# A quarter of the token Gram matrix is mirrored on VectorE and DMA queues instead of computed

**Trace summary.** The page is one execution under the profiler, slowest core; times in us unless marked ns, Lnnn a source line. Parts: engine busy times, 40 slices in busy tenths (PEclk is TensorE's granted clock), DMA queues, the critical chain, the costliest instruction groups (busy, mean ns, idle before and its releaser), DMA issues.

```text
span 355.6 us, 6187 instructions; the slowest of 8 cores (354.6 to 355.6 us)
## 1 busy us (share of the span) xinstructions
PE 343.2 (97%) x2301; PEld 308.8 (87%) x2301; DVE 226.8 (64%) x593; ACT 180.0 (51%) x260; POOL 59.2 (17%) x56
## 2 busy tenths in 40 slices
PE   5799999999999999999999999999999999999996
PEld 4679989788898999888899999888899999888785
DVE  2576489988896886757748286645632635578543
ACT  1466762465776515336785312349865767234320
POOL 2300000330205410025120010031300100250050
PEclk9899999999999999999999998999999999999999
DMA  5320105565555352081154535052100000730281
GB/s 148 103 63 2 62 1 132 120 131 132 131 117 130 71 125 45 8 212 24 41 153 91 118 70 125 6 155 83 60 2 0 3 0 2 154 85 31 45 220 65
DMA packets 27630, 29.02 MB, mean 82 GB/s; under 512 B 7184, under 2 KB 20944, under 8 KB 27600
## 3 DMA queue, kind: packets, MB, share of 16 engines
q1 hardware_dynamic: 22912, 24.10, 27.8%
q10 hardware_dynamic: 4688, 4.53, 5.0%
HBM read 13.80 MB, written 2.23 MB: 45 GB/s over the span
## 4 chain that ended last, share of the span: by engine, by line
PE 86%; SPq 4%; DVE 3%; DMA 3%; ACT 2%; issue 1%; ACTq 1%; DVEq 0%
PE total L939 16%; PE total L894 13%; PE slot L820 8%; PE slot L821 8%; PE total L993 8%; PE slot L823 8%; PE slot L814 5%; PE slot L816 5%; PE slot L815 5%; SPq L347 4%; PE total L989 2%; DMA proj_b_rows<-in_L_conv_proj_b 2%; PE slot L904 2%; PE slot L961 1%; PE slot L963 1%; PE slot L867 1%
## 5 line engine op out<-in xcount | busy, mean ns | idle before, releaser
L894 PE MATMUL total<-e0T,values 128*128 128x128 f32 x512 | 62.9, 280 | 1.0 <-ACT values L534 0.5
L894 PEld LDWEIGHTS total<-e0T,values 128*128 128x128 f32 x512 | 61.2, 195 | 2.8 <-issue 0.8
L939 PEld LDWEIGHTS total<-x,e 128*128 128x128 f32 x512 | 59.7, 192 | 1.1
L939 PE MATMUL total<-x,e 128*128 128x128 f32 x512 | 60.2, 275 | 0.0
L1261 DVE TENSOR_REDUCE negmax<-slot 128x1 f32<-128x1024 f32 x32 | 38.9, 1221 | 18.9 <-PE slot L823 18.2
L554 ACT ACTIVATE e<-slot,negmax 128x1024 f32<-128x1024 f32 x32 | 35.6, 1113 | 25.3 <-DVE negmax L1261 16.0
L578 ACT ACTIVATE e<-slot 128x1024 f32<-128x1024 f32 x32 | 32.6, 1018 | 22.0 <-PE slot L823 21.0
L604 ACT ACTIVATE silu<-slot 128x512 f32<-128x512 f32 x32 | 19.2, 599 | 38.1 <-PE slot L816 35.9
L454 POOL TENSOR_TENSOR e0T<-e0T 128x512 f32<-128x512 f32 x16 | 21.4, 1359 | 101.2 <-DMA e0T<-combine_scratch 100.9
L580 ACT ACTIVATE e<-e 128x1024 f32<-128x1024 f32 x32 | 33.9, 1060 | 0.9
L1340 DVE TENSOR_TENSOR e0T<-silu,slot 128x512 f32<-128x512 f32 x32 | 21.9, 684 | 19.0 <-ACT silu L604 18.8
(11 more groups left out here) (175 smaller groups left out, 594.5 us busy)
## 6 DMA issues: line engine op xcount, KB each, us to landing
e0T<-blocks SPq DMA_DIRECT2D x160, 64.0 KB, 2.0
e0T<-combine_scratch SPq DMA_DIRECT2D x24, 256.0 KB, 6.5
image<-in_x SPq DMA_DIRECT2D x8, 256.0 KB, 3.9
imageT<-in_x_tokens SPq DMA_DIRECT2D x4, 512.0 KB, 4.5
e0T<-blocks ACTq DMA_DIRECT2D x32, 64.0 KB, 2.1
out<-tokens SPq DMA_DIRECT2D x8, 256.0 KB, 2.0
e0T<-combine_scratch ACTq DMA_DIRECT2D x8, 256.0 KB, 4.6
e<-in_L_ffn_W_gate SPq DMA_DIRECT2D x1, 256.0 KB, 4.4
```

What stands on the lines that cost most here:

```text
L894: last = eng.matmul(total[k][:, tile(j)].rearrange("p (a j) -> p a j", a=QUADS), values[:, m, :], exps[:, m], start=(m == 0), stop=(m == T ...
L939: last = eng.matmul(total[k][:, tile(j)], e1[:, t, tile(i)], x1[n % 2][:, t, :], start=(t == 0 and j == 0), stop=(t == T - 1 and j == TK - ...
```

**Timings so far.**

| | before |
|---|---|
| time, median of 3 runs | 359.04 us (358.43 to 362.27) |
| span of the profiled execution, slowest core | 355.6 us (cores 354.6 to 355.6) |
| mean granted TensorE clock of the cores | 0.990 to 0.995 |
| TensorE busy | 343.2 us, 97% |
| VectorE, ScalarE, GpSimd busy | 226.8, 180.0, 59.2 us |
| TensorE busy from 0 to 20 us | 13.90 us |
| TensorE busy from 20 to 340 us | 316.92 us (eight windows of 40 us, summed) |
| TensorE busy from 340 to 356 us | 12.43 us |

**Reference program.**

```python
h = group_norm(x, w, b).reshape(B, C, N)                       # N = 1024, C = 128
q, k, v = split(einsum('oc,bcn->bon', qkv_w, h) + qkv_b, 3)
attn = softmax(einsum('bcn,bcm->bnm', q, k) * C ** -0.5)
x = x + proj(einsum('bcm,bnm->bcn', v, attn))

t = to_tokens(x); l = layernorm(t)
xn = l / (norm(l) + 1e-12)
scores = einsum('bid,bjd->bij', xn, xn)                        # the Gram matrix, symmetric
weights = softmax(scores * scores)
t = t + einsum('bij,bjd->bid', weights, l)

l = layernorm(t)
probs = softmax(l @ router); top 2 of 8 experts
t = t + shared_expert(l) + sum_over_experts(combine * (silu(l @ W_gate) * (l @ W_up)) @ W_down)
```

**Modification.** Of the Gram matrix of each image, the quarter with rows in the tiles 4 to 7 and columns in the first half is no longer computed. Row tiles 0 to 3 are computed whole; row tiles 4 to 7 in their second half only, two of them in one slot (`gram_pair`). The missing quarter of the exponentials is the mirror of the quarter with rows in the tiles 0 to 3 and columns in the second half: VectorE turns it in 32x32 blocks (`turn_grid`), SyncE's queue issues 16 DMAs an image that move the blocks between partitions (`move_grid`), and ScalarE copies the result into `e1` and sums the rows of the copy (`read_turned_rows`). VectorE adds the two parts of those sums. The context products are called by half (`context`), so that the second half can run before the mirrored quarter has come. The order of all streams and of the slots' uses is new; the scratch for dynamic DMA is set to 1024.

```diff
+        turned_grid = sb("turned_grid", [P, QUADS, TK, TK, 32])
+        turned_rows = sb("turned_rows", [P, TK, QUADS, TK * 32])
...
-        e1_rows = sb("e1_rows", [P, 2, T])
+        e1_rows = sb("e1_rows", [P, 2, 2, T])
...
-        context_step = sem("context_step")
+        context_step = [sem(f"context_step{k}") for k in range(K)]
+        grid_done = sem("grid_done")
+        grid_moved = sem("grid_moved")
+        turned_done = sem("turned_done")
+        rows_added = sem("rows_added")
...
+            def move_grid(n, a):
+                if a == 0:
+                    eng.wait_ge(grid_done, TK * (n + 1))
+                    if n > 0:
+                        eng.wait_ge(turned_done, TK * n)
+                for c in range(QUADS):
+                    eng.dma_start(turned_rows[32 * c:32 * c + 32, :, a, :],
+                                  turned_grid[32 * a:32 * a + 32, c].rearrange("p i t j -> p i (t j)"))\
+                       .then_inc(grid_moved, 16)
...
             move_blocks(2, 0, 1)
-            move_blocks(2, 0, 0)
-            move_blocks(2, 0, 3)
             move_blocks(2, 0, 2)
+            move_grid(0, 0)
             load_tokens(2)
+            for i in range(1, 4):
+                move_grid(0, i)
+            move_blocks(2, 2, 1)
             move_blocks(2, 1, 0)
-            move_blocks(2, 1, 2)
             move_blocks(2, 1, 1)
             move_blocks(2, 1, 3)
             move_blocks(2, 2, 2)
+            move_blocks(2, 3, 3)
+            move_blocks(2, 3, 1)
             move_blocks(2, 3, 2)
-            move_blocks(2, 2, 1)
-            move_blocks(2, 3, 1)
             move_blocks(2, 3, 0)
-            move_blocks(2, 3, 3)
             spread_store(0)
             spread_load(0, 0, 0)
...
+            def context_read(n, t, k):
+                if n > 0 and t < T - 1:
+                    eng.wait_ge(context_step[k], (n - 1) * (T - 1) + t + 1)
+                if n > 0 and t == T - 1:
+                    eng.wait_ge(total_filled[k], SUM_PLACE["context", n - 1] + 1)
+
             def exp1(n, t):
+                slot, before = place(n, "gram", t)
+                for k in range(K):
+                    context_read(n, t, k)
+                eng.wait_ge(slot_filled[slot], before + 1)
+                eng.activation(e1[:, t, :], whole(slot), ACT.Square).then_inc(slot_read[slot], 1)
+                eng.wait_ge(slot_read[slot], before + 1)
+                eng.activation(e1[:, t, :], e1[:, t, :], ACT.Exp, accum_out=e1_rows[:, n % 2, 0, t:t + 1])\
+                   .then_inc(e1_done, 1)
+
+            def exp1_pair(n, t):
                 slot, before = place(n, "gram", t)
                 if n == 0 and t == T - 2:
                     eng.wait_ge(weights_split, WEIGHT_PARTS)
-                if n > 0 and t < T - 1:
-                    eng.wait_ge(context_step, (n - 1) * (T - 1) + t + 1)
-                if n > 0 and t == T - 1:
-                    eng.wait_ge(total_filled[K - 1], SUM_PLACE["context", n - 1] + 1)
+                for later in (t, t + 1):
+                    context_read(n, later, K - 1)
                 eng.wait_ge(slot_filled[slot], before + 1)
-                eng.activation(e1[:, t, :], whole(slot), ACT.Square).then_inc(slot_read[slot], 1)
+                eng.activation(e1[:, t:t + 2, cols(K - 1)], slots[slot][:, :, :], ACT.Square)\
+                   .then_inc(slot_read[slot], 1)
                 eng.wait_ge(slot_read[slot], before + 1)
-                eng.activation(e1[:, t, :], e1[:, t, :], ACT.Exp, accum_out=e1_rows[:, n % 2, t:t + 1])\
-                   .then_inc(e1_done, 1)
+                for later in (t, t + 1):
+                    eng.activation(e1[:, later, cols(K - 1)], e1[:, later, cols(K - 1)], ACT.Exp,
+                                   accum_out=e1_rows[:, n % 2, 0, later:later + 1]).then_inc(e1_done, 1)
+
+            def read_turned_rows(n, i):
+                if n == 0 and i == 0:
+                    eng.wait_ge(weights_split, WEIGHT_PARTS)
+                context_read(n, TK + i, 0)
+                eng.wait_ge(grid_moved, 16 * MOVES * (n + 1))
+                eng.activation(e1[:, TK + i, cols(0)].rearrange("p (t a j) -> p t a j", t=TK, a=QUADS),
+                               turned_rows[:, i].rearrange("p a (t j) -> p t a j", t=TK), ACT.Copy,
+                               accum_out=e1_rows[:, n % 2, 1, TK + i:TK + i + 1]).then_inc(turned_done, 1)
 
...
-            def context_tile(n, t):
+            def gram_pair(n, t):
+                slot = fill(n, "gram", t)
+                hi, lo = cosine_parts(n)
+                later = cols(K - 1)
+                for k in range(K):
+                    last = three(slots[slot][:, k, :], hi[:, tile(t + k)], lo[:, tile(t + k)], hi[:, later], lo[:, later])
+                last.then_inc(slot_filled[slot], 1)
+
+            def context(n, t, k):
                 if t == 0:
-                    for k in range(K):
-                        eng.wait_ge(total_read[k], SUM_PLACE["context", n])
+                    eng.wait_ge(total_read[k], SUM_PLACE["context", n])
                 if t % TK == 0:
                     eng.wait_ge(normed1_done, K * n + t // TK + 1)
-                eng.wait_ge(e1_done, n * T + t + 1)
-                for i in range(T):
-                    k, j = divmod(i, TK)
-                    last = eng.matmul(total[k][:, tile(j)], e1[:, t, tile(i)], x1[n % 2][:, t, :],
+                if t < TK or k == K - 1:
+                    eng.wait_ge(e1_done, n * T + t + 1)
+                else:
+                    eng.wait_ge(turned_done, n * TK + t - TK + 1)
+                for j in range(TK):
+                    last = eng.matmul(total[k][:, tile(j)], e1[:, t, tile(k * TK + j)], x1[n % 2][:, t, :],
                                       start=(t == 0 and j == 0), stop=(t == T - 1 and j == TK - 1), skip_group_check=True)
-                    if t == T - 1 and j == TK - 1:
-                        last.then_inc(total_filled[k], 1)
-                if t < T - 1:
-                    last.then_inc(context_step, 1)
+                last.then_inc(context_step[k] if t < T - 1 else total_filled[k], 1)
 
             def turn_normed2(n):
...
+            context(3, 0, 1)
+            context(3, 1, 1)
+            context(3, 0, 0)
+            context(3, 1, 0)
+            context(3, 2, 1)
+            context(3, 2, 0)
             turn_normed2(2)
-            context_tile(3, 2)
-            gram(3, 5)
+            context(3, 3, 1)
+            gram_pair(3, 4)
+            gram_pair(3, 6)
             route(2)
-            gram(3, 6)
-            gram(3, 7)
+            context(3, 4, 1)
+            context(3, 3, 0)
             shared(2)
-            context_tile(3, 3)
             expert(2, 0, 0)
-            context_tile(3, 4)
+            context(3, 5, 1)
             turn_combine(2)
-            for i in range(5, 8):
-                context_tile(3, i)
+            context(3, 6, 1)
+            context(3, 4, 0)
+            context(3, 7, 1)
+            context(3, 5, 0)
+            context(3, 6, 0)
+            context(3, 7, 0)
...
+            def turn_grid(n, t):
+                eng.wait_ge(e1_done, n * T + t + 1)
+                if t == 0 and n > 0:
+                    eng.wait_ge(grid_moved, 16 * MOVES * n)
+                eng.transpose(turned_grid[:, :, :, t, :].rearrange("p c i j -> p i c j"),
+                              e1[:, t, cols(K - 1)].rearrange("p (i c q) -> p i c q", c=QUADS, q=32))\
+                   .then_inc(grid_done, 1)
+
             def invert_rows(n):
-
+                rows = e1_rows[:, n % 2]
                 eng.wait_ge(e1_done, T * (n + 1))
-                eng.reciprocal(e1_rrows[:, :], e1_rows[:, n % 2, :]).then_inc(rrows_done, 1)
+                eng.wait_ge(turned_done, TK * (n + 1))
+                eng.tensor_tensor(rows[:, 0, TK:T], rows[:, 0, TK:T], rows[:, 1, TK:T], ALU.add).then_inc(rows_added, 1)
+                eng.wait_ge(rows_added, n + 1)
+                eng.reciprocal(e1_rrows[:, :], rows[:, 0, :]).then_inc(rrows_done, 1)
...
-    nc = bacc.Bacc("TRN2", target_bir_lowering=False, num_devices=1)
+    nc = bacc.Bacc("TRN2", target_bir_lowering=False, num_devices=1, dynamic_dma_scratch_size=1024)
```

More of the change, by code:

```diff
@@ L504, in _ @@
             ln2_powers(0)
-            for i in range(0, 4):
+            for i in range(0, 3):
                 weigh(0, 0, i)
@@ L709, in _ @@
             exp0(2, 3)
+            exp0(2, 4)
             exp1(0, 2)
-            exp0(2, 4)
+            exp1(0, 3)
             read_attended(1, 1)
-            exp1(0, 3)
-            exp1(0, 4)
             exp0(2, 5)
+            exp1_pair(0, 4)
+            exp1_pair(0, 6)
+            exp0(2, 6)
+            move_blocks(2, 2, 0)
+            for i in range(0, 4):
+                read_turned_rows(0, i)
             read_values(2)
-            exp1(0, 5)
-            exp1(0, 6)
-            exp0(2, 6)
+            move_blocks(2, 2, 3)
             exp0(2, 7)
```

(149 more changed lines are left out.)

403 lines of the change are left out of this document (207 added, 196 removed).

**After the run.** The edit cost 3.6% of the run time.

The change makes the kernel slower. Its time is 1.0356 of the kernel before, with a 95% interval of 1.0302 to 1.0411; the executions that count took 372.08 and 373.41 us, against 358.43 to 362.27 before. The forecast was 351.

The account below looks back on a forecast made before the run. The prediction took TensorE to bound the kernel: 359.0 us, less 11 for 48 Gram matmuls, plus 3 for waits on late moves, gives 351 us, range 347.5 to 356.

Parts of the forecast that it names:

- TensorE sets the end, so work taken off comes off almost in full.: TensorE, busy 343.2 of 355.6 us, idles 3 us from 20 to 340 us; removed work should shorten the span almost fully.
- 48 products at 0.23 us are 11 us.: Gram stage on TensorE: 48 fewer 128x512 matmuls, starting every 0.23 us, save 11 us, not 19.
- VectorE and ScalarE have room.: VectorE gains 16 turns of about 0.65 us, 10 us against 120 us free; ScalarE loses about as much as it gains.
- SyncE's queue is what I worry about; 3 us for all.: 16 added issues an image at 0.7 us, 11 us; waits for late moves put at 3 us for all.
- the slack of the attention products that read the blocks: Image 2's last attention products start at 141.4 us; first block moves they read were among those issued 106 to 137 us.
- the turn of the last image: Last image: four Gram row tiles turned, issued (11 us) and copied within some 14 us of other TensorE work; 1 us wait.
- a help that hides some of the moves: The new order starts earlier and hides some of SyncE's added issues; about 2 us of waits expected over the middle images.

**Why the prediction was wrong.**

The prediction took 11 us off for 48 Gram products, added 3 us for waits, and gave 351 us. The time was 1.0356 of that before, 372.08 and 373.41 us.

**The main cause.** TensorE did lose the work, but other streams then held it up. On core 0 it was busy 334.5 us after and 343.2 before, while its idle time between 20 and 340 us went from 3.1 to 13.6 us, and the slower cores were also granted a lower clock. Two things made most of it, of about the same size, in the 18.4 us between the old order with the quarter left out and nothing put in its place (0.984) and the change (1.036). First, SyncE's queue: the 64 new DMAs cost 0.6 to 0.7 us of issue each, and the moves of image 0's and image 1's quarters stand ahead of block moves that TensorE's attention needs. With each four DMAs joined into one of the same bytes the kernel took 1.011 of the time before, and not 1.036: 8.7 us. With no moves at all it took 1.020, from two executions, so the moves cost 5.5 to 9 us. The same 64 DMAs added to the old kernel made it 1.065. Second, the new order of the streams: with no turns and no moves left in it, it still took 1.0105, where the old order with the same quarter left out took 0.984: 9.5 us. Of these, 3 to 4 us came from two additions on GpSimd that now ran at the same time as VectorE instructions with two inputs (2.35 and 1.92 us instead of 0.15); with the two put back it took 0.999. The last 5 us of the order were not taken apart; the traces have waits of TensorE for moved blocks in it, 2.8 to 4.6 us against 0.4 before. The turns on VectorE cost between nothing and 3.5 us.

**"TensorE sets the end, so work taken off comes off almost in full."** This step failed. The old kernel idled only 3 us of 320, but that said nothing of how close the others stood behind. With the quarter left out and nothing put in its place, 5.7 us of the 11 came off the time. TensorE's first new wait was for ScalarE's exponentials (2.1 us), and its idle time between 20 and 340 us rose from 3.2 to 6.3 us on average.

**"48 products at 0.23 us are 11 us."** Right for the spacing: the new pairs also start a product every 0.23 us. But busy time fell by 8.7 us on core 0, and by 8.4 on average where the quarter was only left out; the other 2.6 us are in part short pauses inside the busy time, and otherwise not resolved.

**"VectorE and ScalarE have room."** Right for ScalarE's copies: leaving them out changed nothing (1.0103 against 1.0105). A turn takes 0.70 us, near the 0.65 forecast, but the busy share was no help with VectorE. Two turns stood ahead of steps for which TensorE waits, and it waited 1.7 to 2.4 us there, against 0.8 us at most without turns and moves. And a 0.15 us instruction became one of 2.35 us by its neighbour on GpSimd.

**"SyncE's queue is what I worry about; 3 us for all."** The right place and 0.7 us an issue, but the term was mis-sized: the moves cost 5.5 to 9 us. Their 11 us an image were set against the slack of the attention products that read the blocks, and against the turn of the last image. The queue also holds VectorE through the blocks buffer, ScalarE behind VectorE and TensorE's other image behind ScalarE: in the old kernel with the 64 issues added, a 10.25 us delay of the queue became a 10.64 us wait of TensorE for an exponential.

**What the prediction did not have.** The clock, and the new order as a price of its own. The order was taken as a help that hides some of the moves, and its price was put at nothing; it measured 9.5 us. As to the clock, behind some gaps of 2 to 3 us, not all, the granted clock was 0.50 (1.2 GHz) for 3.4 us or more. The cores of the two executions that give the ratio had a mean clock of 0.981, against 0.990 to 0.995 before; of 360 us that is 3 to 5 us, an estimate from these figures. It is no third cause beside the two, since it is part of what each run measured, and how much of it the waits bring is open.

**What to carry to other kernels.**

When one engine is 97% busy, ask what stands second, and try it: take the work out with nothing in its place and see how much of it comes off the slowest core. Count a DMA queue's issues, not its bytes, and follow what each late issue holds through buffers into other engines' streams. Price a new order of the streams by itself. When streams are reordered, check which VectorE instructions with two inputs now run beside GpSimd.

**What the runs showed of the hardware that was not expected.**

- An issue on SyncE's queue costs about the same for four times the bytes: 0.60 us (median of 64) for a move of 64 KB over 32 partitions, 0.65 us (median of 16) for one of 256 KB over 128. The Trainium skill, "DMA: Bandwidth & Descriptors", section "Issuing engines are not separate DMA queues", calls the sequencer's time to initiate a DMA usually small relative to the DMA itself. Here 0.6 us of issue stands against 2.1 us to landing. The 16 moves of an image were issued in 10.25 us, 0.64 us apart, so the landings overlapped and the issues did not: it is the issues that set the pace.
- A GpSimd addition of 2.4 us holds a VectorE instruction of 0.15 us until it ends, and with two such additions moved away, 4 us of stretched instructions, the kernel took 3 to 4 us less.
- A gap of TensorE can cost more than itself by the clock: on core 4 of the changed kernel the clock was at 0.50 in four stretches between 110 and 350 us, 20.5 us in all, and TensorE was busy 8.5 us longer than on core 0 for the same products. Three of the four came behind gaps of 2.0 to 2.9 us, the fourth behind no such gap. Not every gap does it: core 0 had one of 1.66 us at 107 us with the clock at 1.00 behind it, and in a second run of the same kernel one of 3.37 us had the full clock behind it.
